# Seven shared PSUM banks in a fixed table, two-bank row maxima, and another order of matmuls in an attention stage

**Trace summary.** The page is one execution under the profiler, slowest core; times in us unless marked ns, Lnnn a source line. Parts: engine busy times, 40 slices in busy tenths (PEclk is TensorE's granted clock), DMA queues, the critical chain, the costliest instruction groups (busy, mean ns, idle before and its releaser), DMA issues. The chain is left out here.

```text
span 4498.9 us, 70010 instructions
## 1 busy us (share of the span) xinstructions
PE 4212.5 (94%) x23748; PEld 1818.5 (40%) x23748; DVE 3298.9 (73%) x5220; ACT 2654.2 (59%) x5113; POOL 373.6 (8%) x444
## 2 busy tenths in 40 slices
PE   6988638999999999999999999999998899999999
PEld 4666402222222222222222222222225788876666
DVE  6877499999999999999999999999960011132332
ACT  4555305777777777777777777777785222222222
POOL 0222364000000000000000000000000100011110
PEclk8999758999999999999999999999999999999999
DMA  4232393000004000004000000000004755532221
GB/s 148 76 104 94 111 154 108 6 4 4 6 4 78 6 4 4 6 4 78 7 4 4 4 6 4 4 6 4 4 6 141 239 196 196 193 102 71 61 63 41
DMA packets 206159, 264.60 MB, mean 59 GB/s; under 512 B 24880, under 2 KB 169520, under 8 KB 204240
## 3 DMA queue, kind: packets, MB, share of 16 engines
q1 hardware_dynamic: 193872, 228.98, 17.7%
q0 software_dynamic: 11904, 31.10, 2.4%
HBM read 184.76 MB, written 74.97 MB: 58 GB/s over the span
## 5 line engine op out<-in xcount | busy, mean ns | idle before, releaser
L1204 DVE TENSOR_REDUCE a_MX<-a_MP 128x1 f32<-128x512 f32 x4096 | 2635.8, 686 | 96.4 <-PE a_MP L1029 59.1
L1122 ACT ACTIVATE a_PT<-a_ST 128x512 f32<-128x512 f32 x4096 | 2107.6, 605 | 730.6 <-PE a_ST L1041 664.9
L1041 PE MATMUL a_ST<-a_QS,a_KS 128*128 128x512 bf16 x4096 | 1079.0, 382 | 28.3 <-ACT a_PT L1122 19.3
L1055 PE MATMUL a_OT<-a_PT,a_VG 128*32 128x512 f32 x8192 | 1091.0, 605 | 0.7 <-ACT a_PT L1122 0.5
L1029 PE MATMUL a_MP<-a_KS,a_QS 64*128 64x512 bf16 x4096 | 815.1, 395 | 92.5 <-DVE a_MX L1204 69.3
L1029 PEld LDWEIGHTS a_MP<-a_KS,a_QS 64*128 64x128 bf16 x4096 | 196.8, 93 | 1362.7 <-DVE a_MX L1204 1330.9
L1041 PEld LDWEIGHTS a_ST<-a_QS,a_KS 128*128 128x128 bf16 x4096 | 319.3, 98 | 552.5 <-ACT a_PT L1122 306.4
L1390 ACT ACTIVATE e_hT<-e_up,e_BF 128x256 f32<-128x256 f32 x312 | 147.9, 474 | 414.1 <-PE e_up L1343 414.0
L1343 PE MATMUL e_up<-e_xT,e_WF 128*128 128x256 f32 x1248 | 324.0, 383 | 0.8 <-DVE e_xT L1400 0.8
L1352 PE MATMUL e_dn<-e_WP,e_hT 128*128 128x256 f32 x1248 | 322.5, 381 | 0.0
L1400 DVE COPY e_xT<-e_tp 128x512 f32<-128x512 f32 x39 | 27.0, 692 | 365.9 <-PE e_tp L1336 365.9
(11 more groups left out here) (221 smaller groups left out, 2664.8 us busy)
## 6 DMA issues: line engine op xcount, KB each, us to landing
e_WF<-Wfc SPq DMA_DIRECT2D x39, 1024.0 KB, 5.0
e_WP<-Wproj SPq DMA_DIRECT2D x39, 1024.0 KB, 7.1
a_QS<-scr_qparts SPq DMA_DIRECT2D x384, 32.0 KB, 9.4
a_KS<-scr_kparts SPq DMA_DIRECT2D x48, 256.0 KB, 12.8
scr_xs<-f_zero SPq DMA_DIRECT2D x1, 9984.0 KB, 33.2
e_XS<-scr_xs SPq DMA_DIRECT2D x39, 256.0 KB, 2.7
scr_ys<-e_Y SPq DMA_DIRECT2D x39, 256.0 KB, 2.1
f_X<-x SPq DMA_DIRECT2D x16, 512.0 KB, 4.7
```

Source lines behind the costliest of these rows:

```text
L1041: T.matmul(ST[:, c % SBANKS, :], KS[j][:, h, u * P:(u + 1) * P], QS[j][:, bass.ds((b * HG + h) * BLK, BLK)], start=True, stop=True).then_i ...
L1055: last = T.matmul(OT[w, :], VG[j][:, u, w], PT[:, (HG * u + h) % RING, :], start=u == 0, stop=u == KT - 1)
L1122: nc.scalar.activation(PT[:, c % RING, :], ST[:, c % SBANKS, :], ACT.Exp, scale=SOFT_SCALE).then_inc(S["exp_done"], 1)
L1204: last = V.reduce_max(MX[n % 2][:, side, x:x + 1], bank(e + side), AX.X).then_inc(S["mp_free"], 1)
```

**Old kernel.**

| what | value |
|---|---|
| median of 3 runs | 4524.78 us (4521.88 to 4526.93) |
| the profiled execution | 4500.64 us, span 4498.9 us |
| PE busy | 4212.5 us (94%) |
| DVE busy | 3298.9 us (73%) |
| ACT busy | 2654.2 us (59%) |
| window 796.0 to 3337.6 us: PE, DVE, ACT busy | 2503.72, 2456.88, 1975.09 us of 2541.60 |
| window 796.0 to 3337.6 us: granted TensorE clock | 1.00 |

**Reference program.**

```python
# x: (1, 4096, 256), 16 heads of 16
q = apply_rope((x_norm @ Wq + bq)...)      # to (B, H, S, hd)
k = apply_rope((x_norm @ Wk + bk)...)
q = q * (1.0 / jnp.sqrt(jnp.float32(hd)))
scores = jnp.einsum('bhqd,bhkd->bhqk', q, k)
attn = jax.nn.softmax(scores, axis=-1)
out = jnp.einsum('bhqk,bhkd->bhqd', attn, v)
```

**Modification.** The 4 + 3 banks become one tile of 7. Fixed tables give each of the four pairs of two rounds its two banks and each of the eight scores its bank. TensorE's order for two rounds becomes weigh, pair, pair, three scores, weigh, pair, five scores, pair. Of the pairs, the second and fourth have neighbouring banks and are reduced by one VectorE instruction over both; the first and third by one per bank. The head uses three pairs of neighbouring banks, all reduced two at a time. The fourth pair waits for the first bank of the third pair only.

```diff
-SBANKS, MBANKS = 4, 3
+ABANKS = 7
+
+MAX_BANKS = ((4, 5), (0, 1), (2, 5), (2, 3))
+SCORE_BANKS = (2, 3, 6, 3, 4, 1, 0, 6)
+HEAD_BANKS = ((0, 1), (2, 3), (4, 5))
+HEAD_TURN, TURN = 6, 4
+PERIOD = len(SCORE_BANKS)
...
+            ends = [HEAD_EVENTS] * len(MAX_BANKS)
...
             def weigh(n, u):
                 j = n // NB % 2
-                pe.wait_ge(S["exp_done"], n * CHUNKS + HG * (u + 1) + SBANKS)
+                pe.wait_ge(S["exp_done"], n * CHUNKS + HG * (u + 1))
...
-                for u in range(KT):
-                    for x in (2 * u, 2 * u + 1):
-                        if x < PAIRS - LEAD and next1:
-                            max_pair(e, *next1, x + LEAD)
-                            e += SIDES
-                        if x >= PAIRS - LEAD and next2:
-                            max_pair(e, *next2, x - PAIRS + LEAD)
-                            e += SIDES
-                        if x % 2 == 0:
-                            if u:
-                                weigh(n, u - 1)
-                            elif n:
-                                weigh(n - 1, KT - 1)
-                            if u == TURN_MAX and next1:
-                                negmax_transpose(e, n + 1)
-                                e += 1
-                    if u < KT - 1:
-                        scores(n, j, b, u + 1)
...
+                for k in range(KT // 2):
+                    c = PERIOD * k + HG
+                    at = n * CHUNKS + c
+                    if k:
+                        weigh(n, 2 * k - 1)
+                    elif n:
+                        weigh(n - 1, KT - 1)
+
+                    pe.wait_ge(S["exp_done"], at - 3)
+                    pe.wait_ge(S["mp_free"], ends[2])
+                    pair(4 * k)
+
+                    pe.wait_ge(S["exp_done"], at - 1)
+                    pair(4 * k + 1)
+
+                    pe.wait_ge(S["mp_free"], ends[3])
+                    issue(c)
+                    issue(c + 1)
+                    pe.wait_ge(S["exp_done"], at)
+                    issue(c + 2)
+                    weigh(n, 2 * k)
+
+                    pe.wait_ge(S["mp_free"], ends[0])
+                    turned = 2 * k + 1 == TURN_MAX and next1
+                    if turned:
+                        negmax_transpose(TURN, n + 1)
+                        event[0] += 1
+                        turned = event[0]
+                    pe.wait_ge(S["exp_done"], at + 1)
+                    pair(4 * k + 2)
+
+                    pe.wait_ge(S["exp_done"], at + 2)
+                    issue(c + 3)
+                    if turned:
+                        pe.wait_ge(S["mp_free"], turned)
+                    if c + HG == CHUNKS and next1:
+                        pe.wait_ge(S["negmax_load"], 16 * SIDES * (n + 2))
+                    issue(c + 4)
+
+                    pe.wait_ge(S["mp_free"], ends[1])
+                    issue(c + 5)
+                    issue(c + 6)
+                    pe.wait_ge(S["exp_done"], at + 3)
+                    issue(c + 7)
+
+                    if c + 3 < CHUNKS:
+                        pe.wait_ge(S["exp_done"], at + 4)
+                    pe.wait_ge(S["mp_free"], ends[2] - 1)
+                    pair(4 * k + 3)
...
+            def two_maxima(n, e, banks, x):
+
+                dve.wait_ge(S["mp_full"], e + SIDES)
+                V.tensor_reduce(MX[n % 2][:, :, x], PS[:, banks[0]:banks[0] + SIDES, :], AX.X,
+                                ALU.max).then_inc(S["mp_free"], SIDES)
```

More of the change, by code:

```diff
@@ L852, in attention, with score_bank, negT_ps @@
         row_store = (S["row_store0"], S["row_store1"])
-        ST = pb("ST", [P, SBANKS, BLK])
-        MP = pb("MP", [P, MBANKS, BLK])
+        PS = pb("PS", [P, ABANKS, BLK])
         OT = pb("OT", [P, BLK])
[L857 to L861, removed]
+        def score_bank(c):
+            return PS[:, SCORE_BANKS[(c - HG) % PERIOD], :]
+        def negT_ps(k):
+            return PS[:, k, :].bitcast(bf16)[0:SHIFTS * HG * TPB, 0:P]
         ring = PT[:].rearrange("p r n -> p (r n)")
@@ L1017, in _, with max_pair @@
             T = nc.tensor
-            def room(e):
-                pe.wait_ge(S["mp_free"], e + 1)
-            def max_pair(e, j, b, x):
+            ends = [HEAD_EVENTS] * len(MAX_BANKS)
+            def max_pair(banks, j, b, x):
                 h, t, kb = x // (TPB * KB), x // KB % TPB, x % KB
-                room(e + SIDES - 1)
                 for side in range(SIDES):
                     hs, half = side * HS + h, slice(side * HALF, (side + 1) * HALF)
-                    T.matmul(bank(e + side), QS[j][half, bass.ds((b * HG + hs) * BLK + t * P, P)],
+                    T.matmul(PS[:, banks[side], :], QS[j][half, bass.ds((b * HG + hs) * BLK + t * P, P)],
@@ L1030, in max_pair @@
                              KS[j][half, hs, kb * BLK:(kb + 1) * BLK], start=True, stop=True).then_inc(S["mp_full"], 1)
-            def negmax_transpose(e, n):
-                room(e)
-                wait_alone(pe, S["negmax_ready"], n + 1, S["spare"])
[L1035 to L1042, removed]
@@ L1044, in scores_first, with head_pair, negmax_transpose @@
-            def scores_first(n, j, b):
-                pe.wait_ge(S["negmax_load"], 16 * SIDES * (n + 1))
-                scores(n, j, b, 0)
+            def head_pair(y, event, j, b, x):
+                if y >= len(HEAD_BANKS):
+                    pe.wait_ge(S["mp_free"], event - SIDES * (len(HEAD_BANKS) - 1))
+                max_pair(HEAD_BANKS[y % len(HEAD_BANKS)], j, b, x)
+            def negmax_transpose(k, n):
+                wait_alone(pe, S["negmax_ready"], n + 1, S["spare"])
+                T.transpose(negT_ps(k), negparts[:].rearrange("p s r c -> p (s r c)"), identb[:]).then_inc(S["mp_full"], 1)
@@ L1048, in weigh, with score @@
+            def score(n, j, b, c):
+                h, u = c % HG, c // HG
+                T.matmul(score_bank(c), KS[j][:, h, u * P:(u + 1) * P],
+                         QS[j][:, bass.ds((b * HG + h) * BLK, BLK)], start=True, stop=True).then_inc(S["qk_done"], 1)
             def weigh(n, u):
                 j = n // NB % 2
-                pe.wait_ge(S["exp_done"], n * CHUNKS + HG * (u + 1) + SBANKS)
+                pe.wait_ge(S["exp_done"], n * CHUNKS + HG * (u + 1))
                 if u == 0:
@@ L1060, in one_block @@
                 n, j = G * NB + b, G % 2
-                e = first_event(n)
-                for u in range(KT):
-                    for x in (2 * u, 2 * u + 1):
-                        if x < PAIRS - LEAD and next1:
-                            max_pair(e, *next1, x + LEAD)
-                            e += SIDES
-                        if x >= PAIRS - LEAD and next2:
-                            max_pair(e, *next2, x - PAIRS + LEAD)
-                            e += SIDES
-                        if x % 2 == 0:
-                            if u:
-                                weigh(n, u - 1)
-                            elif n:
-                                weigh(n - 1, KT - 1)
-                            if u == TURN_MAX and next1:
-                                negmax_transpose(e, n + 1)
-                                e += 1
-                    if u < KT - 1:
-                        scores(n, j, b, u + 1)
-                    elif next1:
-                        scores_first(n + 1, *next1)
+                event = [first_event(n)]
@@ new lines, in pair, with issue @@
+                def pair(x):
+                    if x < PAIRS - LEAD and next1:
+                        max_pair(MAX_BANKS[x % 4], *next1, x + LEAD)
+                    elif x >= PAIRS - LEAD and next2:
+                        max_pair(MAX_BANKS[x % 4], *next2, x - PAIRS + LEAD)
+                    else:
+                        return
+                    event[0] += SIDES
+                    ends[x % 4] = event[0]
+                def issue(c):
+                    if c < CHUNKS:
+                        score(n, j, b, c)
+                    elif next1:
+                        score(n + 1, *next1, c - CHUNKS)
@@ L1083, in _ @@
             pe.wait_ge(S["tri_ok"], 2)
             pe.wait_ge(S["both_ok"], 1)
-            T.matmul(ST[:, 0, 0:NT * NE], tri, flat(both), start=True, stop=True).then_inc(S["counted"], 1)
-            T.matmul(ST[:, 1, 0:NT * NE], ones, flat(both), start=True, stop=True).then_inc(S["counted"], 1)
+            T.matmul(PS[:, 0, 0:NT * NE], tri, flat(both), start=True, stop=True).then_inc(S["counted"], 1)
+            T.matmul(PS[:, 1, 0:NT * NE], ones, flat(both), start=True, stop=True).then_inc(S["counted"], 1)
@@ L1087, in _ @@
             pe.wait_ge(S["first"], FIRST * 16)
+            pe.wait_ge(S["slots_ok"], TOPK)
             for x in range(PAIRS):
-                max_pair(SIDES * x, 0, 0, x)
+                head_pair(x, SIDES * x, 0, 0, x)
             pe.wait_ge(S["ident_ok"], 1)
-            negmax_transpose(SIDES * PAIRS, 0)
+            negmax_transpose(HEAD_TURN, 0)
```

(55 more changed lines are left out.)

**Predicted.** The prediction took TensorE, with VectorE just behind, to bound the attention rounds. From 4524.8 us it took 60 for tile-kind changes, added 10 for tight waits and took 7 for the head: 4468 us, range 4448 to 4512.

**Effect.** The edit saved 1.4% of the run time.

| kernel | median | range |
|---|---|---|
| before | 4524.88 us of 4 runs | 4521.88 to 4526.93 |
| changed | 4463.18 us of 4 runs | 4460.15 to 4465.9 |

The ratio is 0.9864, 95% interval 0.9847 to 0.9881: 61.7 us less. The profiled execution of the changed kernel took 4463.72 us (span 4462.0).

The account below looks back on a forecast made before the run.

Parts of the forecast that it names:

- VectorE's pace: Attention rounds: 0.651 us per narrow maximum, about 1.18 per wide one; VectorE needs 4.97 us for two rounds, off the path.
- TensorE's pace sets the rounds: Attention rounds: the old 2.61 us is TensorE's own, 2.13 us of streams plus 0.48 for four changes of tile kind.
- One change of tile kind fewer is worth 0.12 us in two rounds: Attention rounds: seven changes instead of eight, 5.10 us for two rounds, worth 60 us over the kernel.
- The tight places in the new order: Attention rounds: fourth pair's wait for an exp, sixth score's for the wide maximum, within about 0.05 us; 10 us given back.
- The head: Before the blocks: VectorE paces 76 pairs at 1.39 us; wide maxima take about 1.2, worth 7 us after load waits.

**Why the prediction was right, and where a step missed.**

The main cause of the 61.7 us is that TensorE changes its tile kind seven times in two rounds instead of eight: two rounds take 5.11 us instead of 5.22, which is 53 of the 58.7 us that thirty blocks gained. The prediction had this step and its size. It was wrong on what paces the head and on VectorE's pace, and left the last block out.

**TensorE's pace sets the rounds: right.** The claim was that the old round of 2.61 us is 2.13 us of streams and four changes between kinds of tile, and not VectorE's four reductions. With the reductions of the old kernel cut to 384 of 512 columns VectorE idled 0.27 us at each pair, and the round stayed at 2.61 us; that kernel took 11.6 us less than the kernel before, 4509.9 us.

**One change of tile kind fewer is worth 0.12 us in two rounds: right, and the main cause.** Two rounds went from 5.22 to 5.11 us. With the new banks kept but the pairs placed so that TensorE changes kind eight times again (with one-bank maxima and no wait in the rounds), two rounds took 5.22 us and the kernel 4507.4 us, 0.9972 of the kernel before on the same chip. With the same one-bank maxima and seven changes it took 4465.2 us, 0.9873 of the kernel before. So some 45 of the 61.7 us are this one change per two rounds. The Trainium skill, page "TensorEngine Tiling (Array Packing)", section "Key Properties", says that a change of tiling mode drains TensorE; this case's trace agrees that a change costs time, 0.11 to 0.15 us between 64x128, 128x128 and 128x32 tiles, and nothing visible between two pairs of the same kind (0.54 us for two against 0.32 for one, so 0.22 more for 0.213 of stream). What the 0.12 us consist of is not shown. In the kernel before, the first weight load after a change is recorded together with its matmul (2002.09 and 2002.10 us) and lasts 0.10 us, while within a kind the load lies beside the matmul ahead of it. No run tells a drain from a load that is left uncovered.

**VectorE's pace: the size was off, without harm.** The prediction took 0.651 us for a narrow maximum and 1.18 us for a wide one, so 1.30 against 1.18 for a pair, and put VectorE at 4.97 us for two rounds. The 0.651 was TensorE's pace seen on VectorE. Fed in time, six narrow reductions took 3.68 us, the last 0.68, so 0.60 each, and a wide one 1.13 to 1.14. A pair costs 1.20 or 1.14 us, and a wide maximum saves 0.06 us, not 0.12. VectorE was further off the path than the prediction had it: with every maximum in the blocks taken one bank at a time, the new order still ran at 5.11 us and 4465.2 us, where an expectation built on 0.651 had said 4510 or more. The Trainium skill, page "VectorE: DVE Perf Modes", section "The TRN2 errata — SBUF-src ops pay a fixed extra latency per instruction", gives 120 + N cycles at 0.96 GHz for a source in PSUM, which would be an estimate of 0.66 us for 512 columns. The record of one such reduction lasts 0.68 us here, but for VectorE's pace the measured 0.60 us from start to start decides.

**The tight places in the new order: no cost.** The prediction had given back 10 us for two waits of the new order that it judged to be within 0.05 us of just in time: that of the fourth pair, behind the run of five scores, for an exp, and that of the sixth score for a wide maximum. In the trace neither waits in steady rounds: the five scores and the change to the pair take 1.19 us, all stream and change. How tight the order is showed when the fourth pair was made to wait until VectorE had read both banks of the third pair, and not the first alone: two rounds took 5.50 us and the kernel 4657.0 us. Without the wait for one bank alone the order does not run at TensorE's pace.

**The head: mis-sized, and its pace misread.** The prediction took the old 1.39 us a pair for VectorE's own pace, and gave 7 us for wide maxima at 1.2 us. A pair fell from 1.39 to 1.13 us, and the first score came 16.4 us earlier although it waited 5.2 us for a transfer. In the five other kernels with this head the first score came at 677 to 688 us, against 685.3 in the changed kernel and 701.7 before, so this term is known to some 5 us only. In the old head, with three single banks, a reduction (0.69 us), the next pair of matmuls (0.61 us at a granted clock of 0.50) and the next reduction waited for each other in turn. Two narrow reductions that are fed in time take 1.20 us, so an estimate is that most of the gain, 0.19 of 0.26 us a pair, is due to the six banks and not to the wide maxima. No run separates the two.

**The last block: not in the prediction.** This block computes no maxima. The new order there takes 4.48 us for two rounds instead of 3.93, 9 us in all. Taking out the waits that only the absent pairs need gave back 0.13 us (4459.5 us for the kernel, not told apart from the changed one); the other 0.42 are a score that waits for the exp in a bank which the table uses again three scores later.

**The sum.** Predicted were -60 + 10 - 7 = -57 us, measured -61.7. Traces give -58.7 for thirty blocks. Of these 16 x 0.11 x 30 = 53 are the rounds. The other 6 are what is left of 0.42 us a block at the transposition of the negated maxima, where TensorE's next pair no longer waits for VectorE (0.15 us instead of 0.57), after losses at other joints. Then come -16.4 in the head and +9 in the last block. These make -66; the remaining 4 us lie in the first block and behind the attention, where traces differ by more than that. The missed terms (+10 not lost, 9 more in the head, 9 lost in the last block) had different signs, so that they partly cancelled, by luck, and the total lay nearer to the forecast than its parts.

**What stays open.** In the first block the engines stall for 1 to 5 us at a time beside GpSimd's scatter of rows. The old and the new order both show it, yet one execution of the kernel before ran through without it and was 24 us faster. Its granted clock between 705 and 790 us was 1.00, and 0.84 to 0.92 in the seven traces with stalls. No run here tells what decides that.

**What to carry to other kernels.**

Where an engine shows no gaps and another one keeps step with it, cut the second one's work alone: if the round stays, its even rhythm was the first one's. On TensorE count the changes between tile shapes in a round as well as the columns, at 0.11 to 0.15 us each here, and put work of one shape together; but look what each move uncovers, since moving one pair here also exposed a wait of 0.17 us. When banks are shared by a fixed table, each wait should name the one bank that is needed, and blocks that lack part of the work need a look of their own. Where two engines wait for each other over a few banks, the busy one of the two is not yet the limit: follow the start times around the loop, as in the old head, before a faster instruction is priced.

**What the runs showed of the hardware that was not expected.**

- Back-to-back reductions of 512 f32 columns from PSUM started every 0.60 us when fed, though one lasts 0.68; paced by TensorE they stood 0.63 us (new order) and 0.65 us (old order) apart with no idle time in the profile. A group of back-to-back instructions without gaps is no proof of an engine at its limit.
- One reduction over two banks started the next after 1.13 to 1.14 us, against 1.20 for two reductions, as in this stretch of the changed kernel's first block (timeline of VectorE):

```profile
745.11 1.29 DVE L1259 TENSOR_REDUCE a_MX<-a_PS 128x1 f32<-128x512 f32 x2
746.31 1.22 DVE L1253 TENSOR_REDUCE a_MX<-a_PS 128x2 f32<-128x1024 f32 x1
747.45 0.68 DVE L1259 TENSOR_REDUCE a_MX<-a_PS 128x1 f32<-128x512 f32 x1
```
